# An LSTM-like recurrence: gate inputs kept as two fp16 parts and added by an fp16 identity

### Which function is being tuned?

```python
def step(carry, xs):            # x is the normalized node row; xi = x @ U_i + b_i, and so on
    h, c = carry
    i_t = sigmoid(xi_t + h @ V_i)
    g_t = tanh(xg_t + h @ V_c)
    o_t = sigmoid(xo_t + h @ V_o)
    c_new = h * c + i_t * g_t
    h_new = o_t * tanh(c_new)
    return (h_new, c_new), h_new
```

### What was edited?

`xg` keeps its bytes but holds, for each step, the fp16 value and the fp16 rest of each gate input. ScalarE writes the value, VectorE computes the rest from the same PSUM bank, and the bank is free once the rest is written. VectorE normalizes tiles in the order of the stages, between the rests. `preload` takes six fp16 products with an fp16 identity in place of three fp32 products. The memset of the history is cut to the entries that are read before they are written, and memsets and the splitting of V stand between stages 3 to 6.

```diff
@@ -100,6 +100,7 @@
         Wd = sb("Wd", [P, 2, KH, D], F32)
         tmp = sb("tmp", [P, KH, CW], F32)
         ident = sb("ident", [P, P], F32)
+        ident_h = sb("ident_h", [P, P], FP16)
         ones_h = sb("ones_h", [P, P], FP16)
         ones_f = sb("ones_f", [P, P], F32)
         bcol = sb("bcol", [P, LAYERS, KH], F32)
@@ -203,12 +204,14 @@
         fields2 = wd32[:, EB * P:2 * EB * P].rearrange("p (b e) -> p b e", b=EB)
 
 
-        xg = at32[:, 0:(L + 1) * 3 * GW].rearrange("p (t n) -> p t n", t=L + 1)
         o1 = (L + 1) * 3 * GW
+        xg = at32[:, 0:o1].bitcast(FP16).rearrange("p (t q n) -> p t q n", t=L + 1, q=2)
 
 
         hist = at32[:, o1:o1 + KH * (CH * L + 1)].rearrange("p (k n) -> p k n", k=KH)
         assert o1 + KH * (CH * L + 1) <= NT * ND // 2
+        before = hist[:, :, 0:CH * L].rearrange("p k (c t) -> p k c t", t=L)
+        behind = hist[:, :, 1:CH * L + 1].rearrange("p k (c t) -> p k c t", t=L)
         Ucat = Wcat[:, :, :, :].rearrange("p a k n -> p (a k n)")[:, 0:KH * 3 * D] \
             .rearrange("p (k n) -> p k n", k=KH)
         Vraw = rz[:, 0:KH * 3 * D].rearrange("p (k n) -> p k n", k=KH)
@@ -246,7 +249,7 @@
         wd_done y_done y_hi y_lo cat_added agg_done u_done t1_done t2_done t3_done h_done
         mean2_done norm_ready norm_sum scale_ready
         std2_done rstd2_done x2_bn x2_stat xn2_ready xt2_done xt2_copied
-        u_loaded v_loaded gb_loaded g_done g_stored g_wrap v_hi v_lo st_init
+        u_loaded v_loaded gb_loaded g_done g_stored g_rest g_wrap ident_done v_hi v_lo st_init
         cg_done ci_done co_done gg_done gi_done go_done hc_done c_done tc_done hhi_done h_f32
         hlo_done end_diff end_total end_max end_tr end_flag shift_c noted
         gen_cols gen_hots gen_used y_stored gen_iota_ready graph_flag
@@ -314,6 +317,10 @@
 
         TW = TC * L
 
+        def gate_columns(s, b, q):
+
+            return xg[:, 0:L, q, b * CH + TC * s:b * CH + TC * s + TC].rearrange("p t c -> p c t")
+
         def gate_input_order(transpose, gates):
 
             t = 0
@@ -624,8 +631,7 @@
                 for b in range(3 * KH):
                     n = s * 3 * KH + b
                     act.wait_ge(S["g_done"], n + 1)
-                    dest = xg[:, 0:L, b * CH + TC * s:b * CH + TC * s + TC].rearrange("p t c -> p c t")
-                    nc.scalar.activation(dest, ps[n % 4][:, 0:TW].rearrange("p (c t) -> p c t", c=TC),
+                    nc.scalar.activation(gate_columns(s, b, 0), ps[n % 4][:, 0:TW].rearrange("p (c t) -> p c t", c=TC),
                                          ACT.Identity, bias=gcol[:, b // KH, b % KH:b % KH + 1]) \
                         .then_inc(S["g_stored"], 1)
 
@@ -661,6 +667,8 @@
             nc.vector.memset(draw, 1 << 20).then_inc(S["raw_set"], 1)
             nc.vector.memset(kmax, -3.0e38).then_inc(S["kmax_done"], 1)
             nc.vector.memset(v1[:, :, :, P:P + 1], 1.0).then_inc(S["v_ones"], 1)
+            dve.wait_ge(S["iota_ready"], 3)
+            nc.vector.tensor_copy(ident_h[:, :], ident[:, :]).then_inc(S["ident_done"], 1)
 
             def norm_stats(data, ready, done, stats):
 
@@ -1027,33 +1035,46 @@
             dve.wait_ge(S["std2_done"], 1)
             nc.vector.reciprocal(rstd[:, :], rstd[:, :]).then_inc(S["rstd2_done"], 1)
             dve.wait_ge(S["rstd2_done"], 1)
-            for t in range(NT):
+
+            def normalized(t):
                 if t >= 2:
                     dve.wait_ge(S["xt2_done"], t - 1)
                 nc.vector.tensor_scalar(xn2[:, t % 2], X[:, t, :], stat[:, t, 0:1], rstd[:, t:t + 1],
                                         ALU.subtract, ALU.mult).then_inc(S["xn2_ready"], 1)
 
-
-            dve.wait_ge(S["v_loaded"], 48)
-            nc.vector.tensor_copy(Vhi, Vraw).then_inc(S["v_hi"], 1)
-            dve.wait_ge(S["v_hi"], 1)
-            nc.vector.tensor_tensor(Vlo, Vraw, Vhi, ALU.subtract).then_inc(S["v_lo"], 1)
-            nc.vector.memset(warm[:, :], 0.0).then_inc(S["warm_done"], 1)
-            nc.vector.memset(st[:, 15 * GW:23 * GW], 0.0).then_inc(S["st_init"], 1)
-            nc.vector.memset(cell0, 0.0).then_inc(S["st_init"], 1)
-            nc.vector.memset(h0, 0.0).then_inc(S["st_init"], 1)
-            nc.vector.memset(hist, 0.0).then_inc(S["st_init"], 1)
-            nc.vector.memset(h_hi, 0.0).then_inc(S["hhi_done"], 1)
-            nc.vector.memset(h_lo, 0.0).then_inc(S["hlo_done"], 1)
-            dve.wait_ge(S["g_stored"], (NP // TW) * 3 * KH)
-            nc.vector.tensor_copy(xg[:, L, :], xg[:, 0, :]).then_inc(S["g_wrap"], 1)
-            dve.wait_ge(S["st_init"], 4)
+            def gate_rests(s):
+
+                for b in range(3 * KH):
+                    n = s * 3 * KH + b
+                    dve.wait_ge(S["g_stored"], n + 1)
+                    nc.vector.scalar_tensor_tensor(
+                        out=gate_columns(s, b, 1), in0=ps[n % 4][:, 0:TW].rearrange("p (c t) -> p c t", c=TC),
+                        scalar=gcol[:, b // KH, b % KH:b % KH + 1], in1=gate_columns(s, b, 0),
+                        op0=ALU.add, op1=ALU.subtract).then_inc(S["g_rest"], 1)
+                if s == 3:
+                    nc.vector.memset(warm[:, :], 0.0).then_inc(S["warm_done"], 1)
+                    nc.vector.memset(st[:, 15 * GW:23 * GW], 0.0).then_inc(S["st_init"], 1)
+                    nc.vector.memset(cell0, 0.0).then_inc(S["st_init"], 1)
+                    nc.vector.memset(h0, 0.0).then_inc(S["st_init"], 1)
+                    nc.vector.memset(h_hi, 0.0).then_inc(S["hhi_done"], 1)
+                    nc.vector.memset(h_lo, 0.0).then_inc(S["hlo_done"], 1)
+                if s == 4:
+                    nc.vector.memset(before[:, :, :, SKIP], 0.0).then_inc(S["st_init"], 1)
+                    nc.vector.memset(hist[:, :, 0:1], 0.0).then_inc(S["st_init"], 1)
+                    dve.wait_ge(S["v_loaded"], 48)
+                    nc.vector.tensor_copy(Vhi, Vraw).then_inc(S["v_hi"], 1)
+                if s == 5:
+                    dve.wait_ge(S["v_hi"], 1)
+                    nc.vector.tensor_tensor(Vlo, Vraw, Vhi, ALU.subtract).then_inc(S["v_lo"], 1)
+
+            gate_input_order(normalized, gate_rests)
+            dve.wait_ge(S["g_rest"], (NP // TW) * 3 * KH)
+            nc.vector.tensor_copy(xg[:, L], xg[:, 0]).then_inc(S["g_wrap"], 1)
+            dve.wait_ge(S["st_init"], 5)
 
             def kc(ap):
                 return ap.rearrange("p (k c) -> p k c", k=KH)
 
-            before = hist[:, :, 0:CH * L].rearrange("p k (c t) -> p k c t", t=L)
-            behind = hist[:, :, 1:CH * L + 1].rearrange("p k (c t) -> p k c t", t=L)
 
             def steps(r, first, end, full):
                 with dve.Fori(first // UN, end // UN) as j:
@@ -1359,7 +1380,7 @@
                 for b in range(3 * KH):
                     n = s * 3 * KH + b
                     if n >= 4:
-                        pe.wait_ge(S["g_stored"], n - 3)
+                        pe.wait_ge(S["g_rest"], n - 3)
                     for k in range(KH):
                         ins = nc.tensor.matmul(ps[n % 4][:, 0:TW], Ucat[:, k, col(b)],
                                                hT[:, k, s * TW:(s + 1) * TW], start=(k == 0), stop=(k == KH - 1))
@@ -1368,13 +1389,15 @@
             gate_input_order(transpose, gate_products)
             pe.wait_ge(S["g_wrap"], 1)
             pe.wait_ge(S["v_lo"], 1)
+            pe.wait_ge(S["ident_done"], 1)
 
             def preload(u, t):
 
-                row = xg[:, ds(t, 1), :].rearrange("p t n -> p (t n)")
                 for g in range(3):
-                    nc.tensor.matmul(ps[2 * g + u % 2][:, 0:GW], ident[:, :], row[:, g * GW:(g + 1) * GW],
-                                     start=True, stop=False, skip_group_check=True)
+                    for q in range(2):
+                        part = xg[:, ds(t, 1), q, g * GW:(g + 1) * GW].rearrange("p t n -> p (t n)")
+                        nc.tensor.matmul(ps[2 * g + u % 2][:, 0:GW], ident_h[:, :], part,
+                                         start=q == 0, stop=False, skip_group_check=True)
 
             def steps(r, first, end, full):
                 with pe.Fori(first // UN, end // UN) as j:
```

### What does the profiler show before the change?

How to read it: one execution, slowest core, us unless ns; L and a number is a source line. 1 busy time by engine, 2 the same in 40 slices (tenths; PEclk the granted TensorE clock), 3 DMA queues, 4 the chain that set the end, 5 groups by cost and what they waited for, 6 DMA issues and landing times.

```text
span 1598.5 us, 38781 instructions
## 1 busy us (share of the span) xinstructions
PE 1425.4 (89%) x13438; PEld 1032.1 (65%) x13438; DVE 893.9 (56%) x3041; ACT 573.1 (36%) x2036; POOL 158.3 (10%) x359
## 2 busy tenths in 40 slices
PE   5888866666799999999998999999999999999997
PEld 2465334433344444444456699999999999999995
DVE  5576888888463322241243366666655555555555
ACT  2343377777200110020004744444433333333331
POOL 0030166666100000000000000000000000000000
PEclk9889999999999999999999955555565666656665
DMA  3100000000000000000001000000000000000001
GB/s 106 40 1 1 14 0 0 0 0 0 1 1 1 7 7 0 0 1 0 0 0 40 1 0 0 0 1 0 0 1 2 0 0 0 0 1 0 0 0 66
DMA packets 12727, 11.63 MB, mean 7 GB/s; under 512 B 2148, under 2 KB 12420, under 8 KB 12676
## 3 DMA queue, kind: packets, MB, share of 16 engines
q1 hardware_dynamic: 12676, 10.97, 2.2%
HBM read 8.41 MB, written 2.56 MB: 7 GB/s over the span
## 4 chain that ended last, share of the span: by engine, by line
PE 63%; DVE 14%; POOL 8%; issue 7%; ACT 6%; POOLq 3%; DMA 0%; DVEq 0%; ACTq 0%
PE bank L1376 16%; PE bank L1320 15%; PE bank L1388 12%; PE bank L1141 9%; POOL work L453 4%; DVE Yp L1069 3%; PE bank L1364 3%; PE bank L1340 3%; ACT Yp L651 2%; POOL work L449 2%; POOLq L444 2%; ACT Yp L642 2%; PE bank L1264 1%; PE bank L1218 1%; DVE Yp L1075 1%
## 5 line engine op out<-in xcount | busy, mean ns | idle before, releaser
L1376 PE MATMUL bank<-AT,ident 128*128 (+1 forms) x1878 | 437.4, 399 | 1.2 <-DVE AT L1049 1.2
L1376 PEld LDWEIGHTS bank<-AT,ident 128*128 128x128 f32 x1878 | 387.8, 300 | 1.7 <-DVE AT L1049 1.7
L1388 PE MATMUL bank<-Yp,rz 128*128 128x32 f16 x5952 | 296.2, 189 | 26.1 <-DVE Yp L1075 19.0
L1388 PEld LDWEIGHTS bank<-Yp,rz 128*128 128x128 f16 x5952 | 278.9, 107 | 44.8 <-DVE Yp L1075 29.7
L1320 PE MATMUL bank<-AT,Yp 128*128 (+1 forms) x1200 | 261.5, 379 | 7.5 <-issue 3.6
L1320 PEld LDWEIGHTS bank<-AT,Yp 128*128 (+1 forms) x1200 | 117.1, 98 | 153.6 <-issue 15.6
L1069 DVE TENSOR_TENSOR_SCAN Yp<-Yp 128x128 f32<-128x128 f32 x312 | 132.6, 425 | 142.9 <-ACT Yp L645 133.1
L642 ACT ACTIVATE Yp<-bank 128x64 f32<-128x64 f32 x312 | 71.4, 229 | 313.7 <-PE bank L1388 313.7
L1388 PE MATMUL bank<-Yp,Wd 128*128 128x32 f16 x2208 | 175.4, 186 | 0.0
L1388 PEld LDWEIGHTS bank<-Yp,Wd 128*128 128x128 f16 x2208 | 150.2, 105 | 0.0
L921 DVE TENSOR_SCALAR rz<-iota_u,work 128x640 f16<-128x640 f16 x480 | 148.8, 380 | 0.0
(11 more groups left out here) (194 smaller groups left out, 1541.4 us busy)
## 6 DMA issues: line engine op xcount, KB each, us to landing
out<-X SPq DMA_DIRECT2D x4, 512.0 KB
X<-in_x SPq DMA_DIRECT2D x3, 640.0 KB, 6.0
Wcat<-in_L_gnn_Wf SPq DMA_DIRECT2D x4, 256.0 KB, 3.1
AT<-in_L_mix_Wqkv SPq DMA_DIRECT2D x1, 768.0 KB, 8.4
Wcat<-in_L_gnn_W SPq DMA_DIRECT2D x3, 256.0 KB, 2.8
Wd<-in_L_gnn_W SPq DMA_DIRECT2D x3, 256.0 KB, 4.2
X<-in_x SPq DMA_DIRECT2D x1, 512.0 KB, 8.4
out<-X SPq DMA_DIRECT2D x1, 384.0 KB
```

The lines of the kernel that those rows point to most:

```text
L1376: nc.tensor.matmul(ps[2 * g + u % 2][:, 0:GW], ident[:, :], row[:, g * GW:(g + 1) * GW], start=True, stop=False, skip_group_check=True)
L1388: ins = nc.tensor.matmul(bank[:, o:o + CH], w[:, k, col(b)], h[:, u % 2, k * CH:(k + 1) * CH], start=False, stop=last and k == KH - 1, ski ...
```

### How long did it take before?

| what | value |
|---|---|
| median of 3 runs | 1599.44 us (1599.15 to 1600.81) |
| span of the profiled execution | 1598.5 us |
| PE, DVE, ACT busy | 89%, 56%, 36% of the span |
| gate input stages | about 855 to 914 us |
| coarse steps, granted clock | 914 to 1151 us, 0.50 |
| full steps, granted clock | 1151 to 1576 us, mostly 0.64 (two levels: 0.50 and 1.00) |
| L1376, the identity products of one step, in the chain at clock 0.50 | 1.36 us |
| L1388 products of 32 columns, start to start at clock 0.50 | 27 ns |
| L1005, VectorE on 128x512 f32 from PSUM | 746 ns |
| DVE between the stages and the steps: L1038, L1040, L1045 | 0.95, 1.76, 4.33 us |

### What was expected?

It took each step's chain to bound the recurrence and TensorE the gate stages: 1599.4 us, less 25 us in the steps, plus 17 us in the gate inputs, gives 1591 us, 80% between 1580 and 1607.

### What happened to the run time?

The edit cost 15.0% of the run time.

The changed kernel takes 1840.14 us (median of 4, 1838.8 to 1843.29) against 1600.12 us (1599.15 to 1601.02): ratio 1.150, 95% interval 1.149 to 1.152. The profiled execution took 1839.08 us and spans 1837.5 us. The forecast was 1591 us.

A forecast was written before the change was run, and what follows sets the result against it.

The forecast's parts named there:

- the 312 steps: Recurrence: 128 coarse and 184 full steps, each one chain of products, activations, scan, tanh and next state; count taken as fixed.
- The forecast's rival: Gate stages: new gaps let the clock fall to 1.2 GHz, 52 us of products nearly double, about 1625 us; slower 0.19.
- The steps themselves: Recurrence: coarse steps near 1.75 us, 12 us less; full steps about 2.21 us, 13 us less; together -25 us.
- The six fp16 identity products: Coarse steps: six products of 64 columns should take about 0.3 us and end inside TensorE's idle time.
- the 4.52 us for two full steps: Full steps before: 4.52 us for two at low clock, 2.19 us at high; some 2.28 us at mean clock 0.64.
- The gate stages: Gate inputs: +12 us TensorE idle, +4 us memsets and weight splits, +0.5 us last rest, perhaps +1 us clock; together +17 us.
- The wait for the last rest: Gate stages: VectorE normalizes only after a stage's last rest; TensorE idles some 2.0 us more in each of six, +12 us.
- the rest: Gate stages, VectorE: computing the fp16 rest takes about 0.5 us, from 0.746 us for 512 columns.
- the store: Gate stages: the last store, which the last rest waits for, takes 0.81 us.

### Why was the prediction wrong?

The forecast was 1591 us, 8 us faster; the kernel takes 1840 us, 240 us slower. The main cause is a fifth round of the recurrence that the forecast didn't think of: storing the gate inputs as fp16 value and fp16 rest moves the largest difference between the last two rounds across the bound of 2^-15 at which the rounds stop. With other bounds in the kernels, this difference was found between 0.5 and 0.75 of 2^-15 before the change, and between 1 and 1.25 of it after: the kernel before ran 392 steps with half the bound (1818.9 us) and 312 with three quarters of it (1600.7 us), the changed kernel 312 with five quarters (1627.0 us). So the recurrence runs 392 steps in place of 312. With only the bound doubled, the changed kernel took 1624.8 us and 312 steps: the round costs 215 us. About 177 us of that are 80 steps of 2.21 us, and most of what is left are the 29 empty passes of the loop, 1.13 us each, which the kernel before never entered. That it is the storage is shown by a kernel before that only rounds its stored inputs so, and keeps the fp32 identity product: it ran 392 steps and took 1892.3 us. Setting the whole history to zero again did not bring the 312 back (1847.3 us, 392 steps), and adding the parts in another order moved neither kernel. Why this rounding raises the difference stays open; that it lands above the bound and not below is a matter of these values.

Step by step:

- The forecast took the 312 steps over from the profile as a constant. They are a result of the data: the number of rounds depends on values, and the change alters values. This step failed, and it alone is worth 215 of the 240 us. The forecast's rival did not hold it either; that was a low clock in the gate stages, with about 1625 us. The changed kernel without the extra round did take 1624.8 us, but that the two agree is luck.
- The steps themselves: forecast 25 us less over 312 steps, from coarse ones at 1.75 us and full ones at 2.21 us at either clock. With the bound doubled it was 27.6 us less (633.9 in place of 661.5 us), with coarse steps mostly at 1.73 and full ones at 2.21 us. This was right, and so was the reason: the chain no longer passes through the 1.36 us of fp32 products, and in a full step the products on the state's fp16 rest start 0.06 us after VectorE has written it. TensorE's granted clock fell from 0.62 to 0.50 over the full steps without making them longer. Two readings were off without an effect on the sum. The six fp16 identity products were put at 0.3 us and took 0.51 us in a full step and 0.83 us in a coarse one, but still ended before the state was ready. And the 4.52 us for two full steps were called those of the low clock, which gives 2.26 us a step, less than the mean of 2.28 us that the forecast used; steps wholly at the low clock took 2.32 us, and 2.28 us was the measured mean.
- The gate stages: forecast +17 us, measured +53 us. The wait for the last rest was judged rightly: with the parts written side by side the stages lost 16.1 us, and TensorE idled about 2 us ahead of a stage's transposes. What was mis-sized is a term: the rest was put at 0.5 us, scaled from a VectorE operation that writes adjacent fp32, and the store was left at the 0.81 us it took in fp32. Written as fp16 at a stride of 768 bytes, the rest took 1.67 us and the store 1.68 us or more; side by side they took 0.55 and 0.53 us. The six stores of a stage, and its six rests, took some 6 x 1.5 us, where TensorE's groups of products had followed each other every 1.08 us. So the stores and rests became the bound, and the wait for the last rest grew. TensorE idled some 5 us before the next transposes and ran part of the time at 1.2 GHz (mean clock 0.80, was 0.95).
- The rival that most of these stages would run at half clock came about in part only: 62 of the 192 gate products took more than 0.5 us (7 before), the others 0.43 us, as before.
- The Trainium skill, SBUF — State Buffer, section Specifications (TRN2), says that accesses which each fall into a new 16-byte line pay a penalty. This case's trace agrees: ScalarE took 1.68 us for 320 fp16 elements at a stride of 768 bytes, and 0.53 us for adjacent ones. Why the fp16 store (1.68 us) took twice as long as the fp32 store (0.81 us) at the same stride is shown by no run here.

Without the round the change would still lose: -28 us in the steps, +53 us in the gate stages, 1624.8 against 1599.3 us. With the writes side by side one run took 1588.3 us, 11 us under the kernel before; it ran as many steps, but of another recurrence, since the steps read the gate inputs in a wrong order. A kernel that computes the same recurrence with such writes was not run.

### What carries over to other kernels?

Where a loop ends by a test on computed values, a change of rounding is a change of the number of passes: count an instruction that runs once a step in both profiles before any duration is compared, and find how far from its bound the test ends. Take the cost of a write from a row with the same element size and the same stride, not from one with the same number of elements.

### What was not expected of the hardware?

A strided fp16 write of 320 elements for each partition took 1.68 us on ScalarE, about 5.2 ns an element, twice the 2.5 ns of the fp32 write at the same stride (0.81 us). On VectorE the operation took 1.67 us; it also reads one operand at this stride, so no run shows its write alone. Six in a row overlap a little: 8.95 us on ScalarE, or 1.49 us each. ScalarE took 1.68 us also where VectorE was idle, so it is not the two engines getting in each other's way. A pass of the loop that does nothing but load a flag and branch took 1.13 us.
